# A graph layer by destination buckets: SyncE ahead of the buckets, stores on ScalarE, selector matmuls and squares in place of 18 transposes

### Which function is being tuned?

```python
h = relu(layernorm(x))
values = exp(sum((h[src] @ tokeys.T) * relations[rel] * (h[src] @ toqueries.T), axis=1) / 128)
fr = src + n * rel
values = values / segment_sum(values, fr)[fr]
output = segment_sum(values[:, None] * h[dst], fr).reshape(16, n, 128)
weights = einsum('rb,bij->rij', comps, bases_w)
out = x + relu(einsum('rij,rnj->ni', weights, output))
```

### Which lines change?

SyncE issues the joins and the record load of the next buckets without first waiting for the load before, and ScalarE, no longer SyncE, issues the stores of the outputs. The transposed one-hot of the relations (ORT) is made in another way: DVE computes the relation number of each record as a row (36 tiles x 128), multiplies it with a pair mask into RHS, TensorE spreads it over the partitions with a constant selector SEL in 5 matmuls of up to 512 columns, and ScalarE takes the square of (number minus the partition's relation) and then relu(1 - square). The fourth and fifth matmul use the banks of the first and second again.

```diff
-                def bucket(b, par, rl_total):
-                    if dyn(b) or b < NB:
-                        sp.wait_ge(s["join"], b * 32 + 16)
+                def bucket(b, par):
+                    sp.wait_ge(s["join"], b * 32 + 16)
+                    sp.sem_inc(s["sp_go"], 1)
+                    if dyn(b) or 1 <= b < NB - 1:
+                        join(b + 1, 0)
+                        sp.wait_ge(s["join"], b * 32 + 32)
                         sp.sem_inc(s["sp_go"], 1)
...
-                        if dyn(b) or b >= 2:
-                            sp.wait_ge(s["rl_t"], b - 1)
-                            sp.sem_inc(s["sp_go"], 1)
-                        load_records(b, par)
-                    if dyn(b) or b + 1 < NB:
-                        sp.wait_ge(rl[par], rl_total)
-                        sp.sem_inc(s["sp_go"], 1)
...
                         join(b + 1, 1)
                     if dyn(b) or b >= 2:
-                        store_out(b - 2, par)
+                        sp.wait_ge(s["rl_t"], b - 1)
+                        sp.wait_ge(s["row"], b * 5 - 9)
+                        sp.sem_inc(s["sp_go"], 1)
+                    load_records(b, par)
...
+                def relation_rows(b, par):
+                    dve.wait_ge(s["rl_t"], b + 1)
+                    if dyn(b) or b >= 1:
+                        dve.wait_ge(s["rhs"], b)
+                    v.tensor_copy(RLI, RL[par][:, :]).then_inc(s["row"], 1)
+                    v.tensor_scalar(INVR, PMP, LOHI[0:G, bass.ds(b, 1)], None, ALU.is_lt).then_inc(s["row"], 1)
+                    dve.wait_ge(s["row"], b * 5 + 1)
+                    v.tensor_scalar(RELR, RLI, 7, R - 1, ALU.logical_shift_right, ALU.bitwise_and).then_inc(s["row"], 1)
+                    dve.wait_ge(s["row"], b * 5 + 2)
+                    v.scalar_tensor_tensor(out=INVR, in0=PMP, scalar=LOHI[0:G, bass.ds(b + NB, 1)], in1=INVR,
+                                           op0=ALU.is_ge, op1=ALU.add).then_inc(s["row"], 1)
+                    dve.wait_ge(s["row"], b * 5 + 4)
+                    v.scalar_tensor_tensor(out=ROWR, in0=INVR, scalar=float(R), in1=RELR, op0=ALU.mult, op1=ALU.add)\
+                        .then_inc(s["row"], 1)
+                    dve.wait_ge(s["row"], b * 5 + 5)
+                    if dyn(b) or b >= 1:
+                        dve.wait_ge(s["tp"], b * 5)
+                    v.tensor_tensor(RHS[:], over_b(ROWR, G // 2), over_t(PAIR[:], P), ALU.mult).then_inc(s["rhs"], 1)
...
                         tables(b + 1, 1 - par)
+                        relation_rows(b + 1, 1 - par)
...
-                def spread_relations(b, par):
-                    act.wait_ge(s["ohr"], b + 1)
-                    if dyn(b) or b >= 1:
-                        act.wait_ge(s["tp"], b)
-                    a.copy(ORD[:], OHR[par][:].unsqueeze(2).broadcast_to([P, G, 4, R])).then_inc(s["ord"], 1)
+                def store_out(b, par, n=P):
+                    act.wait_ge(s["o"], b + 1)
+                    act.sem_inc(s["act_go"], 1)
+                    a.dma_start(out[bass.ds(b * P, n), :], O[par][0:n, :]).then_inc(ost[par], 16)
...
                 def bucket(b, par):
-                    act.wait_ge(s["tp"], b + 1)
+                    if dyn(b) or b >= 1:
+                        act.wait_ge(s["ort"], b)
+                    for c, m in enumerate(PAIRS):
+                        act.wait_ge(s["tp"], b * 5 + c + 1)
+                        a.activation(SQ[:, m[0] * P:(m[-1] + 1) * P], bank[TPB[c]][:, 0:len(m) * P], ACT.Square,
+                                     bias=RCOL[:, 0:1]).then_inc(s["oht"], 1)
+                    act.wait_ge(s["oht"], b * 5 + 5)
                     if dyn(b) or b >= 1:
                         act.wait_ge(s["lk"], b * 5)
-                    for k in range(3):
-                        n = min(8, G // 2 - 8 * k)
-                        a.copy(ORT[:, 8 * k:8 * k + n, :].rearrange("p k e -> p (k e)"),
-                               bank[TPB[k]][:, :].bitcast(BF16)[:, 0:n * P]).then_inc(s["oht"], 1)
-                    if dyn(b) or b + 1 < NB:
-                        spread_relations(b + 1, 1 - par)
-                        shared_tile(b, par)
+                    a.activation(ORT[:].rearrange("p k e -> p (k e)"), SQ, ACT.Relu, bias=RCOL[:, 1:2], scale=-1.0)\
+                        .then_inc(s["ort"], 1)
+                    if dyn(b) or b >= 1:
+                        shared_tile(b - 1, 1 - par)
+                    if dyn(b) or b >= 2:
+                        store_out(b - 2, par)
...
                     if dyn(b) or b >= 1:
-                        pe.wait_ge(s["oht"], b * 3)
-                    pe.wait_ge(s["ord"], b + 1)
-                    for k in range(G // 2):
-                        mm = t_.transpose(bank[TPB[k // 8]][:, :].bitcast(BF16)[:, k % 8 * P:(k % 8 + 1) * P],
-                                          ORD[:, 2 * k:2 * k + 2, :, :].rearrange("p k x r -> p (k x r)"), identb[:])
-                    mm.then_inc(s["tp"], 1)
+                        pe.wait_ge(s["oht"], b * 5)
+                    pe.wait_ge(s["rhs"], b + 1)
+                    for c, m in enumerate(PAIRS):
+                        if c >= 3:
+                            pe.wait_ge(s["oht"], b * 5 + c - 2)
+                        t_.matmul(bank[TPB[c]][:, 0:len(m) * P], SEL[:], RHS[:, m[0]:m[-1] + 1, :].rearrange("k m e -> k (m e)"),
+                                  start=True, stop=True).then_inc(s["tp"], 1)
...
                 def lookups(b):
-                    pe.wait_ge(s["oht"], b * 3 + 3)
+                    pe.wait_ge(s["ort"], b + 1)
```

More of the change, by code:

```diff
@@ L196, in program @@
         VR = sb("VR", [P, 8, R], F32)
-        ORD = sb("ORD", [P, G, 4, R], BF16)
+        RHS = sb("RHS", [G, G // 2, P], BF16)
+        PMR = sb("PMR", [G, P], F32)
+        PAIR = sb("PAIR", [G, G // 2], F32)
+        SEL = sb("SEL", [G, P], BF16)
+        RCOL = sb("RCOL", [P, 2], F32)
         RS = sb("RS", [P, 8, R], F32)
@@ L202, in program @@
         O = [sb(f"O{p}", [P, EMB], F32) for p in range(2)]
+        RLI = HT[0][0:G, :].bitcast(I32)
+        INVR = HT[1][0:G, :]
+        RELR = PR[0][0:G, :].bitcast(I32)
+        ROWR = bank[4][0:G, P:2 * P]
+        PMP = bank[4][0:G, 2 * P:3 * P]
+        SQ = WT[:].rearrange("p r i -> p (r i)")[:, 0:G // 4 * P].bitcast(BF16)
         small = M2[0:EP, 0:4, :, :].rearrange("p k x r -> p (k x r)")
@@ L218, in program @@
             g_edges g_prep g_mask g_cnt_mm g_counted g_idx g_rows g_turn_mm g_turned g_lk g_own g_msg
-            g_sum_mm g_added g_out g_stored""".split()
+            row rhs ort mask g_sum_mm g_added g_out g_stored""".split()
         s = {n: sem("s_" + n) for n in names}
@@ L253, in program @@
         VT = bank[3][:, 64 + P:64 + 2 * P]
-        TPB = (5, 6, 7)
+        TPB = (5, 6, 7, 5, 6)
+        PAIRS = [range(4 * c, min(4 * c + 4, G // 2)) for c in range(5)]
         LKB = ((0, 1), (6, 7))
@@ L327, in load_records @@
                     sp.dma_start(RL[par][:, :], stream[bass.ds(row, G), :]).then_inc(rl[par], 16)
-                def bucket(b, par, rl_total):
-                    if dyn(b) or b < NB:
-                        sp.wait_ge(s["join"], b * 32 + 16)
-                        sp.sem_inc(s["sp_go"], 1)
-                        if dyn(b) or 1 <= b < NB - 1:
-                            join(b + 1, 0)
-                            sp.wait_ge(s["join"], b * 32 + 32)
-                            sp.sem_inc(s["sp_go"], 1)
-                        if dyn(b) or b >= 2:
-                            sp.wait_ge(s["rl_t"], b - 1)
-                            sp.sem_inc(s["sp_go"], 1)
-                        load_records(b, par)
-                    if dyn(b) or b + 1 < NB:
-                        sp.wait_ge(rl[par], rl_total)
[L345 to L349, removed]
+                def bucket(b, par):
[4 more added lines that the diff above has]
+                        sp.wait_ge(s["join"], b * 32 + 32)
+                        sp.sem_inc(s["sp_go"], 1)
@@ L350, in bucket @@
                         join(b + 1, 1)
                     if dyn(b) or b >= 2:
-                        store_out(b - 2, par)
-                def store_out(b, par, n=P):
-                    sp.wait_ge(s["o"], b + 1)
-                    sp.dma_start(out[bass.ds(b * P, n), :], O[par][0:n, :]).then_inc(ost[par], 16)
+                        sp.wait_ge(s["rl_t"], b - 1)
+                        sp.wait_ge(s["row"], b * 5 - 9)
+                        sp.sem_inc(s["sp_go"], 1)
+                    load_records(b, par)
@@ L359, in _ @@
+                    if not dyn(b) and b == 0:
+                        sp.wait_ge(rl[0], 16)
+                        join(1, 0)
+                        sp.wait_ge(s["join"], 32)
+                        join(1, 1)
                 join(0, 1)
-                bucket(0, 0, 16)
-                bucket(1, 1, 16)
+                bucket(0, 0)
+                bucket(1, 1)
```

(42 more changed lines are left out.)

### Where does the old version spend its time?

How to read it: one execution, slowest core, us unless ns; L and a number is a source line. 1 busy time by engine, 2 the same in 40 slices (tenths; PEclk the granted TensorE clock), 3 DMA queues, 4 the chain that set the end, 5 groups by cost and what they waited for, 6 DMA issues and landing times.

```text
span 3066.6 us, 32426 instructions
## 1 busy us (share of the span) xinstructions
PE 1551.7 (51%) x9121; PEld 1128.3 (37%) x9122; DVE 1356.1 (44%) x2385; ACT 462.9 (15%) x918; POOL 1652.3 (54%) x1804
## 2 busy tenths in 40 slices
PE   4999922444444444445444444544444454444445
PEld 3666612333332333333333323333333333333234
DVE  7999934324343333434343342434334343433442
ACT  4666611000010100001010000101000010100010
POOL 3444444655646465655646465565655556465653
PEclk8999965666666666666666666666656666665666
DMA  5444411111111111111111111111111111111111
GB/s 154 155 155 155 155 55 31 46 41 41 45 36 47 35 47 38 44 41 41 45 38 45 37 44 43 39 45 37 46 38 43 44 37 45 37 45 38 45 43 29
DMA packets 99826, 170.47 MB, mean 56 GB/s; under 512 B 32492, under 2 KB 48613, under 8 KB 99576
## 3 DMA queue, kind: packets, MB, share of 16 engines
q0 software_dynamic: 51776, 104.48, 13.1%
q1 hardware_dynamic: 47672, 65.57, 6.3%
q10 hardware_dynamic: 352, 0.14, 0.0%
HBM read 112.24 MB, written 59.59 MB: 56 GB/s over the span
## 4 chain that ended last, share of the span: by engine, by line
another core or an unknown queue 39%; issue 21%; DVE 19%; PE 16%; SPq 2%; DMA 1%; DVEq 1%; ACT 0%; POOLq 0%; ACTq 0%
PE bank L1199 6%; DVE arena L825 4%; DVE CX L790 3%; PE bank L1184 2%; PE bank L1276 2%; PE bank L1319 2%; DVE stage L768 2%; DVE WC L801 1%; DVE pay_all L784 1%; PE bank L1152 1%; DVE OHR L766 1%; PE bank L1307 1%; DVE pay_all L815 1%; SPq L326 1%
## 5 line engine op out<-in xcount | busy, mean ns | idle before, releaser
L492 POOL DMA_INDIRECT arena<-Z_messages,IDX x1568 | 1483.3, 946 | 1140.7 <-issue 961.9
L1319 PE MATMUL bank<-arena 128*128 128x128 f32 x3528 | 693.3, 353 | 705.6 <-issue 696.8
L1319 PEld LDWEIGHTS bank<-arena 128*128 128x128 f32 x3528 | 629.8, 263 | 771.1 <-issue 768.6
L799 DVE TENSOR_SCALAR WC<-bank 128x128 f32<-128x128 f32 x49 | 14.3, 292 | 1104.3 <-remote 1069.6
L1101 ACT COPY pay_all<-bank 128x1024 bf16<-128x1024 bf16 x147 | 108.0, 807 | 2115.6 <-remote 2089.2
L1307 PE MATMUL bank<-pay_all 128*128 128x256 bf16 x882 | 180.1, 347 | 304.8 <-DVE arena L825 235.8
L825 DVE TENSOR_TENSOR arena<-stage,bank 128x512 f32<-128x512 bf16 x441 | 268.9, 681 | 12.9 <-remote 12.5
L768 DVE TENSOR_TENSOR stage<-bank,NLF 128x4608 bf16<-128x4608 f32 x49 | 242.4, 4948 | 0.0
L1307 PEld LDWEIGHTS bank<-pay_all 128*128 128x128 bf16 x882 | 86.8, 113 | 380.2 <-DVE arena L825 284.7
L1276 PE MATMUL bank<-stage,OHR 128*128 128x512 bf16 (+1 forms) x441 | 201.1, 625 | 3.5 <-DVE arena L825 2.5
L1199 PE MATMUL bank<-WT,HT 128*128 128x512 f32 x392 | 185.4, 612 | 0.0
(11 more groups left out here) (211 smaller groups left out, 1721.3 us busy)
## 6 DMA issues: line engine op xcount, KB each, us to landing
Z_messages<-stage SPq DMA_DIRECT2D x192, 256.0 KB
arena<-Z_messages,IDX POOLq DMA_INDIRECT x1568
X<-in_x SPq DMA_DIRECT2D x4, 768.0 KB, 12.8
out<-O SPq DMA_DIRECT2D x48, 64.0 KB
bucket_streams<-bucket_streams SPq DMA_DIRECT2D x97, 18.0 KB
arena<-in_L_gnn_bases_w SPq DMA_DIRECT2D x1, 1024.0 KB, 15.0
bucket_streams<-arena SPq DMA_DIRECT2D x1, 882.0 KB
RL<-bucket_streams SPq DMA_DIRECT2D x49, 18.0 KB
```

The lines of the kernel that those rows point to most:

```text
L492: g.indirect_dma_start(Gbuf[par][:, k, :], None, Z, bass.IndirectOffsetOnAxis(IDX[turn][:, k:k + 1], 0))\
L1319: return t_.matmul(bank[2][:, 0:EMB], OW[:, k, :], Gbuf[par][:, k, :], start=start, stop=stop)
```

### How long did it take before?

| what | value |
|---|---|
| time, median of 3 (lowest, highest) | 3066.53 us (3064.29, 3066.7) |
| profiled execution: time; span | 3068.32 us; 3066.6 us |
| busy share of the span | TensorE matmul 51%, weight load 37%, DVE 44%, ScalarE 15%, GpSimd 54% |
| granted TensorE clock, mean of the span | 0.672 |
| chain that ended last | another core or an unknown queue 39%, issue 21%, DVE 19%, PE 16% |

### Faster or slower?

Change in run time: -1.8%.

| | before | after |
|---|---|---|
| time, median (lowest, highest) | 3066.61 us (3063.64, 3069.62), 10 runs | 3042.17 us (2992.62, 3050.19), 9 runs |
| profiled execution: time; span | 3068.32; 3066.6 us | 3040.92; 3039.2 us |
| TensorE matmul, weight load, DVE, ScalarE, GpSimd busy | 51, 37, 44, 15, 54% | 48, 33, 50, 17, 54% |

The ratio of the comparison is 0.9823, 95% interval 0.9772 to 0.9875; it counts only executions within 1.5% of the fastest, here a lone 2992.62 us, which leaves out most of them, so the ratio of the medians, 3042.17 / 3066.61 = 0.9920, is the figure that stands for the usual execution. The time lies in the forecast range, above the forecast 2990 us.

A forecast was written before the change was run, and what follows sets the result against it. Bound by the bucket stage's loop through GpSimd and TensorE: gathers plus a gap of waiting additions. Of 119 us from fewer TensorE instructions, some 75 were taken off, records and DVE steps cancelling: 2990 us, range 2850 to 3110.

The forecast's parts named there:

- the first term: Bucket stage, TensorE: 13 fewer pairs of load and matmul ahead of the additions shrink the gap 2.5 us, 119 us over 47 buckets.
- The loop: Bucket stage through GpSimd and TensorE: period about 40 us of gathers plus a 13.73 us gap ending with TensorE's last addition.
- Thirteen more additions before the end: TensorE: 13 more additions pass before the gathers end, at 0.195 us each 2.5 us per bucket, 119 us over 47.
- I let these two cancel: Per bucket: earlier records save TensorE up to 4.3 us of wait; DVE's new steps ahead of the lookups cost about 4.
- The way to the other side: Fourth and fifth matmul wait for late squares, all 72 additions fall behind the gathers: 300 us more, 3365 us; slower 0.30.
- The off-path terms: ScalarE's work grows from 4.3 to about 5 us and stays off the loop.

### Why was the prediction right, and where it was wrong?

**The main cause.** The change saves time because TensorE has 13 pairs of weight load and matmul fewer to issue ahead of its 72 additions (the matmuls that add up a bucket's gathered rows), and gives most of that back because DVE does about 4 us of new work ahead of the lookups. With 13 of the 18 transposes left out of the kernel before and nothing else taken away it took 2999.55 us, 0.9793 of before. With DVE's new row steps moved behind the weighted one-hots the changed kernel reached the same 0.9793; as it was made, the medians stand at 0.9920. The 24 us found are a third of the 76 us forecast, and the forecast range of 2850 to 3110 us held the time of no change too: that the time lies in it says little. What was right is the direction, and the mechanism of the first term.

**The loop** was read rightly. The period is a gather round of about 40 us and a gap, GpSimd's idle time between two rounds, that ends with the additions; GpSimd starts 0.8 us after the last of them in every kernel here, and the time followed the gap: 13.8 us before, 13.4 after, 12.5 with five transposes.

**Thirteen more additions before the end** was the right mechanism, mis-sized. I put it at 13 x 0.195 = 2.5 us a bucket, 119 us, and then took only some 75 us, in case the backlog counts time rather than instructions. It counts instructions. In the kernel before, TensorE passed 12 to 15 additions at once under the gathers before it began to creep, and 27 to 30 with five transposes; in the changed kernel it was 27 in each of the ten rounds in which this run ended under the gathers, though it began anywhere from 20.6 to 33.6 us after the round's first gather. The run of additions that is left for the end fell from 49.5 to 35.5, so 14 more had passed. But this alone gave 1.3 us a bucket and 66 us, since the price was too high: that last run gets faster on its way. Over 44 rounds of the kernel before its first twelve additions took 0.21 us apiece and its last twelve 0.11, and it is the fast ones that fall away. 14 x 0.11 is 1.6 us, and the last run started 0.3 us later.

**"I let these two cancel"** is the step that failed: records loaded earlier (4.3 us a bucket) against DVE's new steps (4 us). Neither is worth its length. SyncE running ahead took away the whole wait for the records, but in the kernel before with that part and the stores alone DVE waited for TensorE's count matmuls instead, 308.9 in place of 159.9 us over 37 buckets, and the kernel took 3077.14 us, 0.4% more than before. DVE's 4 us move the weighted one-hots from 3.4 to 7.4 us after a round's first gather. In the changed kernel DVE then took up the counts 12.5 us after their matmuls were over, on average over 44 rounds, against 0.9 us before, and the additions started 38 us after the round's first gather in place of 24. When the row steps were moved away, that delay fell to 0.3 us, and DVE's wait for the counts over the buckets from 587.5 to 4.5 us. The long delay came only with both parts together: with SyncE's part and the stores alone it was 4.3 us; with the row steps ahead of the lookups, but SyncE and the stores as before, it was 1.8 us, and the kernel took 3020.33 us (0.9844).

**The way to the other side**, all 72 additions behind the gathers, came true in 21 of 44 rounds, but I had the wrong cause and price for it. The wait for the squares is not what puts them there: with the two waiting matmuls moved behind the additions the kernel took 3052.1 us, no less than after, and with the row steps moved as well it was slower (0.9831) than with these alone (0.9793). A late start is not a loss in itself either. In 15 rounds the additions started from 2.7 us before the end of the last gather to 1.6 us behind it; they then ran nearly or wholly without a pause, and the gaps were the shortest of all, 10.9 to 12.5 us: 72 additions that run together take 9.69 us in one round of the trace, about what 50 took with the creep (9.74). The 16 rounds with an earlier start had 13.0 us on average. It is the 11 rounds with a start 3.3 us or more behind the last gather that pay: 16.4 us on average, up to 17.9.

**The off-path terms** held: with the row steps moved, the changed kernel has ScalarE's squares and stores and the same 0.9793 as the kernel before with five transposes, so they cost nothing that can be seen. What I left out was 5.0 us, once, by which the first gather starts later.

**What stays open** is what drains slowly. The Trainium skill, "Perfetto Trace Analysis", in the section on the per-instruction lifecycle, says that the propagation of a semaphore falls outside the window that a profile shows for an instruction. In two buckets of this trace 10 and 17 us lie between the end of the count matmuls and DVE's start on them, outside both windows; that it is propagation is not shown. A number of instructions that pass before TensorE creeps fits instructions that are held up on their way in, the late starts of DVE and ScalarE fit signals held up on their way out as well; no run here separates the two. Nor is it shown why SyncE's part and the row steps together make DVE late: the count matmuls ended 17.0 us after the round's first gather, no later than before (18.2), and whether the length of the row steps or their number does it was not tested. That the gathers are the reason is read from when the creep ends; no run leaves them out. The scatter of the changed kernel (2992.62 to 3050.19 us, against 3013.53 to 3020.19 with the row steps moved) fits additions that start early in some rounds and late in others, but that was not tested.

### What carries over to other kernels?

Where an engine creeps while another's gathers run, count its instructions and what is queued just ahead of them, not its busy time: 13 pairs of 0.1 us each were worth 66 us. Price what falls away at the speed of the instructions that fall away, here 0.11 us apiece, and not at the mean of the run, 0.195. Work put on an idle engine is not free for that: 4 us of it ahead of the lookups took back most of the gain, and behind them nothing that shows. A wait removed at the front of such a stretch can come back as a later signal, as the wait for the records did here, so test each half of a change alone.

### What did the runs show of the hardware that was not expected?

Under the indirect gathers TensorE issues load and matmul in steps of 0.70 us or multiples of it, after a first run without a pause (with five transposes 28 additions in 5.80 us, then one every 2 to 3 us). That run is a number of instructions and not a time. Counted from a round's first gather it ended after 54 to 57 pairs of load and matmul in the kernel before, 56 in the changed one, 56 to 59 with five transposes, 57 to 59 with the row steps moved, and 63 with the row steps and two selector matmuls moved. In this last kernel the additions began from 18.9 to 33.3 us after the first gather, and 28 of them passed at once in each of 44 rounds.

ScalarE's squares start in the same steps: 1728.43, 1731.93, 1734.03 and 1736.83 us, so 5, 3 and 4 times 0.70, though each takes 0.69. DVE's own instructions, once it has started, keep their usual distance. Before, the first run, the last steps of the creep and its end read so (timeline of 1700 to 1800 us; the last three lines are weight loads):

```profile
1729.85 3.32 PE L1319 MATMUL bank<-arena 128*128 128x128 f32 x14 [0.41 <-issue]
...
1754.44 0.28 PEld L1319 LDWEIGHTS bank<-arena 128*128 128x128 f32 x1 [0.41 <-issue]
...
1755.14 0.28 PEld L1319 LDWEIGHTS bank<-arena 128*128 128x128 f32 x1 [0.41 <-issue]
1755.84 7.46 PEld L1319 LDWEIGHTS bank<-arena 128*128 128x128 f32 x47 [0.41 <-issue]
```

The slow stretch ends some 5 us after GpSimd's last gather has been issued (1750.55 and 1755.84 us before; 4.8 to 6.1 us in all rounds of the five kernels in which every round creeps), and what waits then goes on at once: ScalarE at 1755.94. Three stretches of the same bucket (length; busy time and instructions of PE, PEld, DVE, ACT and POOL; granted clock, DMA share, GB/s):

```profile
1752.00:1755.50 3.50, 1.88 (x4) 1.14 (x4) 0.00 (x0) 0.00 (x0) 0.00 (x0) 0.50 0.00 0
1756.00:1760.00 4.00, 4.00 (x19) 4.00 (x20) 3.55 (x11) 2.15 (x3) 0.00 (x0) 0.50 0.00 0
1761.00:1763.40 2.40, 2.40 (x24) 2.39 (x23) 1.88 (x6) 0.49 (x1) 0.00 (x0) 1.00 0.00 0
```

In the first TensorE still creeps although the DMA engines move nothing, so it is not held up by transfers under way at that time. In the second and third the additions run without a pause; the granted clock is 0.50 (1.2 GHz) at first and 1.00 (2.4 GHz) at the end, which is the 0.21 and the 0.11 us of an addition.
